# Three edits around the first slots of a scan: B copies later, C products later, and products on zeros on TensorE

## The chip, the cores and the metric

The kernel runs on the 8 cores of one Trainium2 chip. Each core computes two of the 16 images, with no exchange between cores. The metric is device time in microseconds of the slowest core, for one launch. TensorE (PE in the rows) multiplies, VectorE (DVE), ScalarE (ACT) and GpSimd (POOL) work element by element, and SyncE (SP) issues DMAs. TensorE has two clock levels, 1.2 and 2.4 GHz; the profile gives the granted clock as a share of the upper one.

## What is computed

The reference normalises an image in groups, runs a Mamba-like block on three orders of its pixels, adds the result to the image, and adds an attention over neighbourhoods (three window sizes) behind a second normalisation. The part that matters here is the selective scan, cut to its core:

```
xz = u @ in_proj_w.T;  xm, z = split(xz)
xc = silu(conv over 4 taps of xm)
dt, Bm, Cm = parts of xc @ x_proj_w.T;  dt = softplus(dt @ dt_proj_w.T + b)
h  = exp(dt * A) * h + (dt * xc) * Bm      # 1024 steps in sequence, 16 states a channel
y  = sum over states of h * Cm
```

## The kernel before

**Units and tiles.** A unit is one image in one pixel order: 2 x 3 = 6 units (U 0 to 5). A unit has 64 channels of 16 states in two halves of the 1024 steps: 8 tiles of 128 rows and 1024 steps, so 48 tiles (T 0 to 47) in all.

**A tile** takes these steps. TensorE spreads dt over the states ("decay", L1122, or L957 for T 0 and 1) into one of two PSUM places, and ScalarE takes exp(A dt) in place (item "tile", L1396, shown in rows as L1262). TensorE spreads dt x ("input", L1102 or L957) into one PSUM place, and VectorE multiplies it by B (item "tile", L1661). VectorE scans along the steps (L1668). GpSimd multiplies by C (L1824), and after two tiles TensorE sums over the states ("sum", L1139). VectorE's multiplication of tile T >= 6 waits for the sum that frees its place in a ring of six.

**Order.** Each engine works through its own list, in order. `schedule()` writes the five lists: `put` appends items now, on all engines or on those in `on`; `at(slot, ...)` keeps items for the end of slot T on TensorE and, with `lag=1`, one slot later on the others; `finish(T)` appends them. A slot is one tile: decay(T), sum, tile(T), scan(T - 1), input(T + 1), then what `at` kept. An item without work on an engine costs nothing there. Semaphores order the engines against each other.

**Unit 0's start.** TensorE makes in_x, in_z and dt; ScalarE and VectorE turn dt into softplus: "sp_exp" and "sp_log" are ScalarE's (three operations on `hs`, 1 + e and log among them), "sp_max" (L1625) and "sp_fix" (L1631, L1634) VectorE's, and "dtx" (L1639) multiplies by xc. "bc" of unit 0 is four products (L1079): (0, 0) and (0, 1) are the halves of B, copied to `arena` by VectorE (L1618), (0, 2) and (0, 3) those of C, copied by ScalarE. They share two PSUM banks, so (0, 2) waits for the copy of (0, 0) and (0, 3) for that of (0, 1). The item ("bc", 0, 3) stands twice in TensorE's list, ahead of slot 0 and in it; readers wait for the second. decay(1) waits until ScalarE has copied both halves of C. Tiles 0 and 1 take dt and dt x from `hs`; from tile 2 on they come as bf16 parts ("hi", "mid", "lo"; "rest" between them) that a DMA ("stack", L917) rearranges, and input(2) waits for it.

**Slots 1 to 7** also hold unit 1's softplus on VectorE, the variance products of image 1 ("var", L1034), in_z and in_x of unit 2 (L1068), ScalarE's table change and silu in slot 5, and the skip product (L1145) in slot 6.

**Products on zeros.** The item ("warm", n) issues n bf16 products of 96 x 96 by 96 x 512 on a zeroed part of `ys` into the PSUM bank of y, which is used by the first sum (end of slot 5) and by no one between the first sections and then. They have no reader.

```
elif name == "warm":
    if item[1] == 4:
        pe.wait_ge(warm_zeroed, 1)
    for n in range(item[1]):
        nc.tensor.matmul(y_ps[0:C, :], warm[0:C, 0:C], warm[0:C, :], start=True, stop=True)
```

Of the kernel before, what the change touches and what calls it, by code (L numbers as in the profile page):

```python
# [160 lines left out]
def schedule():  # L161
# [4 lines left out]
    def put(*items, on=ENGINES):  # L166
        for engine in on:
            work[engine].extend(items)

    def at(slot, *items, lag=1, on=ENGINES):  # L170

        for engine in on:
            beside.setdefault((engine, slot + lag * (engine != "pe")), []).extend(items)
# [11 lines left out]
    def values(I, size):  # L185
# [13 lines left out]
        ("var", 0, 1), ("xhat", 0, 1), ("flip", 0, 0, 1), ("flip", 0, 1, 1), ("half", 1), conv(1, 9, 12))  # L199
    put(("result", 1, 0), ("result", 1, 1), on=("dve",))  # L200
    put(("in_x01", 0), ("in_x", 0), ("in_x", 1), ("in_z", 0), ("dt", 0), ("in_z", 1), ("dt", 1), ("bc", 0, 0),
        ("bc", 0, 1), ("bc", 1), ("bc", 0, 2), ("bc", 0, 3), ("decay", 0, 0), ("input", 0, 0), on=("pe",))
    put(("silu_table",), ("in_x", 0), ("in_x", 1), ("ln_table",), ("dt", 0), ("sp_exp", 0), ("sp_log", 0), ("dt", 1), ("bc", 1), ("hi", 0, 0), ("bc", 0, 2),
        ("hi", 0, 1), on=("act",))
    put(("in_z", 0), ("in_z", 1), ("flip", 0, 2, None), ("bc", 0, 0), ("bc", 0, 1), ("sp_max", 0), ("sp_fix", 0), ("dtx", 0), on=("dve",))
    put(("xn4", 2), ("bc_store", 1), on=("sp",))
    put(("rest", 0, 0), ("lo", 0, 0), on=("pool",))
    at(0, ("stack", 0), ("bc", 0, 3), ("sp_exp", 1), ("sp_log", 1), lag=0)
# [159 lines left out]
LAG = 4  # L368
PV_LAG = 8
WORK = schedule()  # L370


# [1580 lines left out]
```

## Time and profile before

| | us |
|---|---|
| median of 3 runs | 369.98 (369.09 to 370.4) |
| the profiled execution's own time | 370.33 |
| its span, slowest core (7) | 368.5 |
| its spans, all cores | 361.1 to 368.5 |
| TensorE busy, core 7 | 292.8 (79%) |
| VectorE busy, core 7 | 291.1 (79%) |
| ScalarE busy, core 7 | 212.5 (58%) |

A busy share is a mean over stages: convolutions until about 45 us, the scan until 262 us, attention behind it. Times in the rows are counted from the first instruction of a core. A row of the timeline has its start, its duration (several merged instructions have one), the engine, the line, the operation, out<-in, the shape and the count, and in brackets how long the engine had been idle and whose work ended that.

### The profile page before, as it was taken

What the parts mean: (1) busy time and instruction counts of PE and PEld (TensorE: products, weight loads), DVE (VectorE), ACT (ScalarE), POOL (GpSimd) and SP (SyncE); (2) the same over time, 40 slices, a digit from 0 to 9 for tenths busy, and PEclk for the clock granted to TensorE, in tenths of its full rate; (3) what the DMA queues carried; (4) which work ended last, traced back from release to release, by engine and by line L of the source; (5) the groups of instructions that cost most, each with busy time, mean ns of one, the idle gap of its engine ahead of it and who ended that gap; (6) DMA issues with size and microseconds to landing.
All of it is one profiled execution on the core that took longest, in us unless ns stands there. A gap on an engine that the chain in (4) does not pass through costs nothing.

```text
span 368.5 us, 4786 instructions; the slowest of 8 cores (361.1 to 368.5 us)
## 1 busy us (share of the span) xinstructions
PE 292.8 (79%) x1477; PEld 119.0 (32%) x1477; DVE 291.1 (79%) x546; ACT 212.5 (58%) x450; POOL 204.5 (55%) x185
## 2 busy tenths in 40 slices
PE   5999985778686767668768696589797999997884
PEld 4334321212111111111121121113257757875652
DVE  5734467984999799999989999999744465887883
ACT  1113586447764773684465473265453897886781
POOL 1621002593568847984864597597811767363550
PEclk9999998555865896986685989558995599998999
DMA  7787442722042801450260044000593029700101
GB/s 204 166 58 100 66 66 67 196 83 77 0 63 67 198 3 37 118 115 4 70 141 0 15 108 94 0 0 16 87 119 36 0 47 127 90 3 12 35 2 43
DMA packets 16507, 25.18 MB, mean 68 GB/s; under 512 B 3038, under 2 KB 10768, under 8 KB 16482
## 3 DMA queue, kind: packets, MB, share of 16 engines
q1 hardware_dynamic: 16082, 24.52, 35.5%
q10 hardware_dynamic: 400, 0.35, 0.4%
q8 instruction: 12, 0.20, 0.2%
q14 instruction: 13, 0.11, 0.1%
HBM read 11.88 MB, written 3.57 MB: 42 GB/s over the span
## 4 chain that ended last, share of the span: by engine, by line
PE 41%; DVE 27%; issue 16%; ACT 9%; DMA 5%; ACTq 0%; DVEq 0%; SPq 0%; POOL 0%
DVE hs L1668 10%; PE psum L1025 6%; DVE hs L1661 6%; PE psum L1122 3%; DMA qk_st<-parts 3%; PE psum L1139 3%; PE psum L1226 3%; PE psum L1102 3%; PE psum L1249 2%; PE psum L1181 2%; PE psum L1190 2%; DVE stack L1712 2%; ACT stack L1262 2%; PE psum L1206 2%; PE psum L1068 2%
## 5 line engine op out<-in xcount | busy, mean ns | idle before, releaser
L1824 POOL TENSOR_TENSOR hs<-hs,arena 128x1024 f32<-128x1024 f32 x47 | 111.5, 2371 | 61.8 <-DVE hs L1668 24.5
L1668 DVE TENSOR_TENSOR_SCAN hs<-psum,hs 128x1024 f32<-128x1024 f32 x48 | 109.4, 2279 | 1.1 <-ACT psum L1262 1.1
L1262 ACT ACTIVATE psum<-psum,a_col 128x1024 f32<-128x1024 f32 x48 | 52.0, 1084 | 67.8 <-PE psum L1122 67.5
L1661 DVE TENSOR_TENSOR hs<-psum,arena 128x1024 f32<-128x1024 f32 x48 | 58.2, 1213 | 15.0 <-PE psum L1102 8.5
L1851 POOL TENSOR_TENSOR stack<-stack,rden 128x384 f32<-128x384 f32 (+4 forms) x50 | 36.4, 727 | 36.5 <-DVE rden L1719 36.1
L1122 PE MATMUL psum<-stack,pick_dt 96*128 96x512 bf16 x92 | 36.8, 491 | 22.4 <-DVE hs L1668 22.4
L1102 PE MATMUL psum<-stack,pick_dt 96*128 96x512 bf16 x92 | 37.7, 502 | 15.3 <-DVE hs L1661 11.2
L1262 ACT ACTIVATE stack<-stack,mx 128x192 f32<-128x192 f32 (+4 forms) x100 | 41.2, 414 | 13.9 <-DVE mx L1712 13.8
L1139 PE MATMUL psum<-hs,consts 128*32 128x512 f32 x192 | 34.5, 799 | 0.2 <-DVE hs L1672 0.2
L1712 DVE CUSTOM_DVE_ANT_0 stack<-psum,bias 128x192 f32<-128x192 f32 (+4 forms) x100 | 27.3, 309 | 7.8 <-PE psum L1206 7.2
L1226 PE MATMUL psum<-consts,stack 128*96 128x128 f32 (+4 forms) x164 | 27.6, 285 | 1.7 <-POOL stack L1851 0.7
L775 DVE COPY xz<-psum 96x512 f32<-96x512 f32 (+1 forms) x32 | 21.7, 678 | 7.1 <-PE psum L1226 6.9
L1122 PEld LDWEIGHTS psum<-stack,pick_dt 96*128 96x128 bf16 x92 | 7.4, 110 | 61.1 <-DVE hs L1668 41.1
L1102 PEld LDWEIGHTS psum<-stack,pick_dt 96*128 96x128 bf16 x92 | 7.1, 109 | 56.3 <-DVE hs L1661 30.0
L1190 PE MATMUL psum<-wts,early 96*80 96x32 f32 (+4 forms) x164 | 19.1, 274 | 1.1 <-ACT xseq L1262 0.7
L1226 PEld LDWEIGHTS psum<-consts,stack 128*96 128x96 f32 (+4 forms) x164 | 18.6, 137 | 3.9 <-issue 1.9
L1190 PEld LDWEIGHTS psum<-wts,early 96*80 96x80 f32 (+4 forms) x164 | 18.5, 197 | 2.6 <-ACT xseq L1262 0.8
L1262 ACT ACTIVATION_READ_ACCUMULATOR stack<-stack,mx 128x1 f32 (+3 forms) x100 | 18.8, 188 | 0.0
L1262 ACT ACTIVATE part<-arena 128x512 bf16<-128x512 f32 x20 | 12.3, 624 | 7.5 <-DVE arena L1639 4.5
L830 POOL TENSOR_TENSOR hs<-hs,part 128x512 f32<-128x512 f32 x1 | 1.2, 1156 | 25.2 <-ACT part L1262 25.2
L1719 DVE RECIPROCAL rden<-den 128x2 f32<-128x2 f32 (+3 forms) x50 | 8.0, 161 | 7.0 <-ACT stack L1262 6.8
L1262 ACT ACTIVATE small<-psum,eps 96x1 f32<-96x1 f32 x4 | 1.0, 257 | 19.9 <-PE psum L1003 18.3
(203 smaller groups left out, 529.8 us busy)
## 6 DMA issues: line engine op xcount, KB each, us to landing
arena<-bc_scratch SPq DMA_DIRECT2D x10, 512.0 KB
stack<-part SPq DMA_DIRECT2D x24, 192.0 KB, 3.8
qk_st<-parts SPq DMA_DIRECT2D x12, 192.0 KB, 6.1
hs<-parts SPq DMA_DIRECT2D x12, 192.0 KB, 6.1
xn<-xseq SPq DMA_DIRECT2D x4, 512.0 KB, 6.4
xin<-in_x SPq DMA_DIRECT2D x2, 384.0 KB, 6.8
out<-xin SPq DMA_DIRECT2D x4, 192.0 KB, 2.2
plane_scratch<-plane_scratch SPq DMA_DIRECT2D x2, 332.8 KB
```

Of the source, the lines that this page charges most:

```text
L1025: i = nc.tensor.matmul(conv_ps[I][k], g, mixed[I][:, k, :, x0:x0 + W], start=x0 == 0, stop=x0 == 2)
L1102: i = nc.tensor.matmul(dx_ps[:, columns(h)], pick_dt[:, t // 2, :], stack[:, v, 1, 2 * h + t % 2, :], start=True, stop=True)
L1122: i = nc.tensor.matmul(dt_ps[T % 2][:, columns(h)], pick_dt[:, t // 2, :], stack[:, U % 2, 0, 2 * h + t % 2, :], start=True, stop=True)
L1139: i = nc.tensor.matmul(y_ps[o:o + CB, :], sum_states[:, m, :], hs[:, (U * TILES + 2 * m + g) % RING, columns(h)], start=m == 0, stop=m == ...
L1190: m = nc.tensor.matmul(front[0:nk, index * CB:(index + 1) * CB], positions(xg[:, br, :], br, i, c), v_w[:, br, :], start=True, stop=True)
L1226: m = nc.tensor.transpose(pt_ps[0:nk, bank(I, p), o:o + nq], sc[0:nq, ring(I, p), h, at:at + nk], ident[0:nq, 0:nq])
L1262: return nc.scalar.activation(out, in_, func, **k)
L1661: tt(hs[:, T % RING, :], dx_ps, bc[:, v, 0, :], ALU.mult).then_inc(u_done, 1)
L1668: nc.vector.tensor_tensor_scan(state, dt_ps[T % 2], state, 0.0, ALU.mult, ALU.add).then_inc(scan_done, 1)
L1712: nc.vector.tensor_tensor_reduce(sc[0:nq, r, h, 0:nk], s_ps[0:nq, bank(I, p), h * SEG:h * SEG + nk], bias(br, i, h), -1.0, 3e38, ALU.add, ...
L1824: tt(state, state, bc[:, v, 1, :], ALU.mult).then_inc(hc_done, 1)
L1851: tt(e, e, rden[0:nq, r, :].rearrange("p (h o) -> p h o", o=1).to_broadcast([nq, HEADS, nk]), ALU.mult).then_inc(norm_done, 1)
```

## The change

It has three edits, all in `schedule()`. VectorE copies B's halves behind dtx and no longer ahead of sp_max. TensorE makes (0, 2) behind the first decay and input, makes (0, 3) once, in slot 0, and ScalarE copies (0, 2) in slot 0. Five products on zeros stand ahead of the first decay and at the end of each of the slots 0 to 4.

```
     put(("in_x01", 0), ("in_x", 0), ("in_x", 1), ("in_z", 0), ("dt", 0), ("in_z", 1), ("dt", 1), ("bc", 0, 0),
-        ("bc", 0, 1), ("bc", 1), ("bc", 0, 2), ("bc", 0, 3), ("decay", 0, 0), ("input", 0, 0), on=("pe",))
-    put(... ("dt", 1), ("bc", 1), ("hi", 0, 0), ("bc", 0, 2),
+        ("bc", 0, 1), ("bc", 1), ("warm", 5), ("decay", 0, 0), ("input", 0, 0), ("bc", 0, 2), on=("pe",))
+    put(... ("dt", 1), ("bc", 1), ("hi", 0, 0),
         ("hi", 0, 1), on=("act",))
-    put(("in_z", 0), ("in_z", 1), ("flip", 0, 2, None), ("bc", 0, 0), ("bc", 0, 1), ("sp_max", 0), ("sp_fix", 0), ("dtx", 0), on=("dve",))
+    at(0, ("bc", 0, 2), lag=0, on=("act",))
+    for n in range(5):
+        at(n, ("warm", 5), on=("pe",))
+    put(("in_z", 0), ("in_z", 1), ("flip", 0, 2, None), ("sp_max", 0), ("sp_fix", 0), ("dtx", 0), ("bc", 0, 0), ("bc", 0, 1), on=("dve",))
```

Lines below the diff move down by three. VectorE from the flip to the first multiplication, before (L1618 copies B, L1625 to L1634 are softplus, L1639 is dtx, L1661 is tile 0):

```order
L1611 TENSOR_SCALAR xseq<-early,wts 32x1024
L1618 COPY arena<-psum 128x512 x2
L1625 SCALAR_TENSOR_TENSOR hs<-hs 128x512
L1631 SCALAR_TENSOR_TENSOR hs<-hs 128x512
L1634 TENSOR_TENSOR hs<-hs 128x512
L1639 TENSOR_TENSOR hs<-hs,xz 128x512
L1661 TENSOR_TENSOR hs<-psum,arena 128x1024
```

and the same place after:

```order
L1614 TENSOR_SCALAR xseq<-early,wts 32x1024
L1628 SCALAR_TENSOR_TENSOR hs<-hs 128x512
L1634 SCALAR_TENSOR_TENSOR hs<-hs 128x512
L1637 TENSOR_TENSOR hs<-hs 128x512
L1642 TENSOR_TENSOR hs<-hs,xz 128x512
L1621 COPY arena<-psum 128x512 x2
L1664 TENSOR_TENSOR hs<-psum,arena 128x1024
```

The two copies have moved from the front of the chain to its end. TensorE from B and C of unit 0 to the first product of slot 3, before (xz by qk_st: bc of unit 0; hs by qk_st: decay and input of tiles 0 and 1; stack by pick_dt: those from tile 2 on):

```order
L1079 MATMUL psum<-xz,qk_st 128x512 x2
L1083 MATMUL psum<-xz,wts 32x512 x2
L1079 MATMUL psum<-xz,qk_st 128x512 x2
L957 MATMUL psum<-hs,qk_st 128x512 x6
L1079 MATMUL psum<-xz,qk_st 128x512
L957 MATMUL psum<-hs,qk_st 128x512 x2
L1102 MATMUL psum<-stack,pick_dt 128x512 x2
L1122 MATMUL psum<-stack,pick_dt 128x512 x2
L1102 MATMUL psum<-stack,pick_dt 128x512 x2
L1034 MATMUL psum<-sq,consts 96x512
```

and after:

```order
L1086 MATMUL psum<-xz,wts 32x512 x2
L981 MATMUL psum<-ys 96x512 x5
L960 MATMUL psum<-hs,qk_st 128x512 x4
L1082 MATMUL psum<-xz,qk_st 128x512
L960 MATMUL psum<-hs,qk_st 128x512 x2
L981 MATMUL psum<-ys 96x512 x5
L1082 MATMUL psum<-xz,qk_st 128x512
L960 MATMUL psum<-hs,qk_st 128x512 x2
L1105 MATMUL psum<-stack,pick_dt 128x512 x2
L981 MATMUL psum<-ys 96x512 x5
L1125 MATMUL psum<-stack,pick_dt 128x512 x2
L1105 MATMUL psum<-stack,pick_dt 128x512 x2
```

A group of five (ys by ys) stands ahead of the first decay; those of slots 0 and 1 stand behind input(1) and behind input(2), and the latter is the first L1105. One of the three bc products behind L1086 is gone.

## Rows read from the trace of the kernel before

**Rows 1.** The page's first line.
```profile
span 368.5 us, 4786 instructions; the slowest of 8 cores (361.1 to 368.5 us)
```

**Rows 2.** Spans and mean granted clock of two cores.
```profile
core 5: 361.1 us, clock 0.887
...
core 7: 368.5 us, clock 0.829
```

**Rows 3.** Timeline of core 7, from unit 0's softplus to input(2).
```profile
48.87 0.80 DVE L1611 TENSOR_SCALAR xseq<-early,wts 32x1024 f32<-32x1024 f32 x1
48.90 1.81 ACT L1262 ACTIVATE hs<-hs 128x512 f32<-128x512 f32 x3
...
50.14 1.05 PE L1083 MATMUL psum<-xz,wts 128*32 128x512 f32 x4
50.24 1.29 DVE L1618 COPY arena<-psum 128x512 f32<-128x512 f32 x2 [0.57 <-PE psum L1079]
...
51.57 0.69 DVE L1625 SCALAR_TENSOR_TENSOR hs<-hs 128x512 f32<-128x512 f32 x1
...
53.81 0.69 DVE L1639 TENSOR_TENSOR hs<-hs,xz 128x512 f32<-128x512 f32 x1
...
57.37 1.23 DVE L1661 TENSOR_TENSOR hs<-psum,arena 128x1024 f32<-128x1024 f32 x1 [2.87 <-PE psum L957]
...
64.55 2.28 DVE L1668 TENSOR_TENSOR_SCAN hs<-psum,hs 128x1024 f32<-128x1024 f32 x1
...
65.01 1.01 PE L1102 MATMUL psum<-stack,pick_dt 96*128 96x512 bf16 x2 [2.46 <-DMA stack<-part]
```

**Rows 4.** Timeline of core 5, tile 0 to the scan of tile 1.
```profile
53.87 1.99 PE L957 MATMUL psum<-hs,qk_st 64*128 64x512 f32 x8 [1.22 <-DVE hs L1634]
...
55.97 1.23 DVE L1661 TENSOR_TENSOR hs<-psum,arena 128x1024 f32<-128x1024 f32 x1 [1.51 <-PE psum L957]
...
64.05 2.28 DVE L1668 TENSOR_TENSOR_SCAN hs<-psum,hs 128x1024 f32<-128x1024 f32 x1
```

**Rows 5.** Busy time by stretch, core 7; behind POOL: granted clock, DMA share, GB/s.
```profile
65.00:81.00 16.00, 12.06 (x25) 2.79 (x26) 15.47 (x12) 7.82 (x11) 11.84 (x6) 0.50 0.51 149
81.00:92.00 11.00, 9.50 (x24) 2.57 (x22) 3.96 (x4) 7.69 (x9) 5.24 (x3) 0.50 0.27 72
```

**Rows 6.** Busy time by stretch, core 5 (PE, PEld, DVE, ACT, POOL).
```profile
78.00:82.00 4.00, 4.00 (x16) 0.62 (x12) 2.66 (x2) 2.58 (x3) 3.28 (x3) 0.57 0.00 1
82.00:92.00 10.00, 6.64 (x30) 2.09 (x26) 8.99 (x7) 7.53 (x10) 6.16 (x4) 1.00 0.30 78
```

**Rows 7.** Timeline of core 7, VectorE: tiles 3, 4 (scan), 6, 7, 8 (scan).
```profile
69.08 1.23 DVE L1661 TENSOR_TENSOR hs<-psum,arena 128x1024 f32<-128x1024 f32 x1 [0.53 <-PE psum L1102]
...
78.35 2.28 DVE L1668 TENSOR_TENSOR_SCAN hs<-psum,hs 128x1024 f32<-128x1024 f32 x1
...
84.84 1.23 DVE L1661 TENSOR_TENSOR hs<-psum,arena 128x1024 f32<-128x1024 f32 x1 [3.63 <-PE psum L1139]
...
91.68 1.23 DVE L1661 TENSOR_TENSOR hs<-psum,arena 128x1024 f32<-128x1024 f32 x1 [3.41 <-PE psum L1102]
...
100.11 2.27 DVE L1668 TENSOR_TENSOR_SCAN hs<-psum,hs 128x1024 f32<-128x1024 f32 x1
```

**Rows 8.** Timeline of core 5, VectorE: tiles 4 (scan), 6, 7, 8 (scan).
```profile
77.81 2.27 DVE L1668 TENSOR_TENSOR_SCAN hs<-psum,hs 128x1024 f32<-128x1024 f32 x1
...
82.20 1.23 DVE L1661 TENSOR_TENSOR hs<-psum,arena 128x1024 f32<-128x1024 f32 x1 [1.54 <-PE psum L1139]
...
86.43 1.22 DVE L1661 TENSOR_TENSOR hs<-psum,arena 128x1024 f32<-128x1024 f32 x1 [0.80 <-PE psum L1102]
...
94.86 2.28 DVE L1668 TENSOR_TENSOR_SCAN hs<-psum,hs 128x1024 f32<-128x1024 f32 x1
```

**Rows 9.** Timeline of core 7, TensorE: products on zeros at the start; an input product.
```profile
10.38 2.35 PE L978 MATMUL psum<-ys 96*96 96x512 bf16 x5
...
93.22 0.61 PE L1102 MATMUL psum<-stack,pick_dt 96*128 96x512 bf16 x2
```

More of the change, by code:

```diff
@@ L201, in schedule @@
     put(("in_x01", 0), ("in_x", 0), ("in_x", 1), ("in_z", 0), ("dt", 0), ("in_z", 1), ("dt", 1), ("bc", 0, 0),
-        ("bc", 0, 1), ("bc", 1), ("bc", 0, 2), ("bc", 0, 3), ("decay", 0, 0), ("input", 0, 0), on=("pe",))
-    put(("silu_table",), ("in_x", 0), ("in_x", 1), ("ln_table",), ("dt", 0), ("sp_exp", 0), ("sp_log", 0), ("dt", 1), ("bc", 1), ("hi", 0, 0), ("bc", 0, 2),
+        ("bc", 0, 1), ("bc", 1), ("warm", 5), ("decay", 0, 0), ("input", 0, 0), ("bc", 0, 2), on=("pe",))
+    put(("silu_table",), ("in_x", 0), ("in_x", 1), ("ln_table",), ("dt", 0), ("sp_exp", 0), ("sp_log", 0), ("dt", 1), ("bc", 1), ("hi", 0, 0),
         ("hi", 0, 1), on=("act",))
-    put(("in_z", 0), ("in_z", 1), ("flip", 0, 2, None), ("bc", 0, 0), ("bc", 0, 1), ("sp_max", 0), ("sp_fix", 0), ("dtx", 0), on=("dve",))
+    at(0, ("bc", 0, 2), lag=0, on=("act",))
+    for n in range(5):
+        at(n, ("warm", 5), on=("pe",))
+    put(("in_z", 0), ("in_z", 1), ("flip", 0, 2, None), ("sp_max", 0), ("sp_fix", 0), ("dtx", 0), ("bc", 0, 0), ("bc", 0, 1), on=("dve",))
     put(("xn4", 2), ("bc_store", 1), on=("sp",))
```

## The prediction

> **What bounds the kernel now.** I read the spans of the cores first. They run from 361.1 to 368.5 us [rows 1], the slowest core sets the time, and the mean granted clock goes with it: 0.887 on core 5, 0.829 on core 7 [rows 2]. The profiled execution took 370.33 us, so 1.83 us lie around the slowest span; the median of the runs shown is 369.98, 0.35 below it. I sum against 370.33.
>
> Next, where do cores 5 and 7 part? I followed the scans on VectorE. The scan of tile 1 begins at 64.55 us on core 7 and 64.05 on core 5 [rows 3, 4]; that of tile 8 at 100.11 and 94.86 [rows 7, 8]. So of the 7.4 us between the two spans 5.25 are there before tile 8, and 4.75 of them arise between tiles 1 and 8. The two cores do the same work; the clock differs. On core 7 TensorE is granted 0.50 of full speed, its lower level of 1.2 GHz, from 65 to 92 us [rows 5]; core 5 has 0.57 from 78 to 82 us and then 1.00, the upper level of 2.4 GHz [rows 6].
>
> Does VectorE care? From the scan of tile 1 to that of tile 4 it does not: 13.80 us on core 7 (64.55 to 78.35), 13.76 on core 5 (64.05 to 77.81) [rows 3, 4, 7, 8], and VectorE is busy 15.47 of the 16 us from 65 to 81 [rows 5]. After tile 4 it does. It waits 3.63 us for the first sum over states (L1139) and 3.41 us for the input product of tile 7 on core 7; on core 5 these waits are 1.54 and 0.80 us [rows 7, 8]. That is the stage in which the clock is paid for. Ahead of it the first scans hang on one chain: softplus on VectorE, products of decay and input on TensorE, multiplication of tile 0.
>
> **The change part by part.** *The two B copies move behind dtx.* On core 7 they take 1.29 us from 50.24, and sp_max starts right behind at 51.57 [rows 3]. Its own inputs are there sooner: the flip ends at 48.87 + 0.80 = 49.67, and the first of three ScalarE operations that began at 48.90 and take 0.60 each ends at 49.5. So sp_max can start at about 49.7. From its start to the end of dtx is 53.81 + 0.69 - 51.57 = 2.93 us, hence dtx ends at 52.6 in place of 54.5, and the copies at 52.6 + 1.3 = 53.9.
>
> *Five products ahead of the first decay.* The last product of bc(1) ends at 51.2 [rows 3]. Two bf16 products of 512 columns take 0.61 us at clock 1.00 and 1.01 at 0.50 [rows 9, 3]; each further one adds about 0.21 or 0.42, so five take 0.61 + 3 x 0.21 = 1.2 us at the upper level; at the program's start five of these same products took 2.35 us [rows 9], which fits the lower one. They end at 52.4, when dt, 0.7 us ahead of dtx, has been there since 51.9: a loss of 0.5. Decay and input of tile 0 take 1.99 us together on core 5 [rows 4], so they end at 54.4, with the copies done at 53.9. Tile 0's multiplication moves from 57.37 to about 54.45 on core 7 and from 55.97 on core 5.
>
> *From tile 0 to the scan of tile 1* it is 7.18 us on core 7 (57.37 to 64.55) and 8.08 on core 5 (55.97 to 64.05) [rows 3, 4]. ScalarE's changed queue has both C copies between mid of unit 0 and sp_exp of unit 1, and the product of bc(0, 3) stands behind the five of slot 0, so I take the longer: 54.45 + 8.08 = 62.5. **Gain: 2.0 us on core 7, 1.5 on core 5**; with 7.18 it would be 0.9 more, with ScalarE in the way some 1 us less. The store of unit 0's parts hangs on the same VectorE operation and moves by about as much, so the product that waits for its DMA moves from 65.01 to 63.0.
>
> *One bc(0, 3) product disappears* (it ran twice) and bc(0, 2) moves; both lie in TensorE idle time, and C is first read by GpSimd, which has its own wait for unit 1's dt. I cost both at nothing; without that cover each is 1 us of TensorE.
>
> *Five products at the end of slots 0 to 4.* Slot 0's run while VectorE does rest, scan and multiplication: hidden. Those of slot 1 stand behind input(2), which waits for the DMA of the parts: TensorE sat idle 2.46 us there [rows 3], and still will. I expect the clock to fall there as it does now. At the lower level slot 1 would be input 1.0, five products 2.1, decay 0.85, and input(3) would end at 63.0 + 1.0 + 2.1 + 0.85 + 1.0 = 68.0; VectorE, 13.8 us from scan 1 to scan 4, would want it at 66.8 (scan 1 until 64.8, 1.2 for tile 2, 0.7 for dtx). It waits 0.53 us for it now [rows 7], so the new loss is 0.7 us; if the clock does not fall the old wait goes, a gain of 0.5. Slots 2 to 4 keep TensorE full at the lower level: 12.06 us busy of 16 now [rows 5] plus four times 2.1. A full TensorE is what stood ahead of the rise on core 7 at 92 us (9.50 busy of 11 in that stretch, [rows 5]). So I take one fall and a quick recovery: **cost 0.4 us**, with -0.5 and +0.9 as ends.
>
> The Trainium skill's page "TensorE: Matmul & The Clock Gate" (Part 1, "What's actually happening") says that activity releases the throttle and that idleness brings it back. By that rule products in a row that waits for a DMA are no help against this fall, and a full queue right behind it is; by it alone the cost would be the +0.7 above, and the trace agrees in direction (2.46 us idle, then 0.50).
>
> *Tiles 5 and 6 at the upper level.* From the scan of tile 4 to the multiplication of tile 7: 91.68 - 78.35 = 13.33 us on core 7, 86.43 - 77.81 = 8.62 on core 5 [rows 7, 8]. If the clock is up when slot 5 begins, core 7 takes core 5's figure: **gain 4.7 us on core 7, 0 on core 5** (a little more on both, as core 5 was at 0.57 until 82 us). No products are added there; the sums, the variance product and the skip keep TensorE busy 6.64 of 10 us at clock 1.00 on core 5 [rows 6].
>
> *Sum on core 7:* 2.0 - 0.4 + 4.7 = 6.3 us, so 362.2. On core 5: 1.5 - 0.4 = 1.1, so 360.0. The others lie between; cores with another history after tile 8 differ by 2 us there (268.4 us from 100.11 to the end on core 7, 266.2 from 94.86 on core 5). The slowest of eight I put a little above core 7's figure, at 362.5: 6.0 less than 368.5, and the time is 370.33 - 6.0 = **364.3 us**.
>
> **The rivals.** *A, slower: the zeros do not lift the clock.* If products on zeros count for nothing, or the low level lasts for another reason, slots 1 to 4 carry 4 x 2.1 = 8.4 us more of TensorE in a stretch with 3.9 us idle [rows 5]: 4.5 us late at tile 5, against 2.0 won ahead: 370.33 + 2.5 = 372.8. It decides if the granted clock is still 0.50 at the end of slot 4. For it: in the rows the clock rose behind products on data only, and five products on zeros at the start took the slow 2.35 us. Against it: those at the start had small products among them and stopped early. By the page's rule above, which speaks of how busy the engine was, zeros would count and this rival falls; no run here shows that yet.
>
> *B: the clock is up in slots 1 to 4 and falls again in slots 5 and 6.* Nothing is added where VectorE waits. Then the front's 2.0 us and about 0.5 remain: 367.8. For it: core 5 itself is at 0.57 from 78 to 82 us [rows 6].
>
> *C: the front's gain is eaten.* With ScalarE's copies in the way (1 us), the slot 1 loss at its end (0.9) and the clock as before, nothing is left: 370.2.
>
> **How the numbers follow.** Forecast 0.58, B 0.20, A 0.13, C 0.09. The forecast's own span is 361.5 (no fall, and the longer front gain) to 367. To hold 8 in 10 the range takes in B and most of C: 361.5 to 370.2; A and the outer ends stay out. 0.3% is 1.1 us, about what a measurement of this kernel can tell from no change: faster than that 0.77 (forecast and B), within 0.10 (C and the edge of B), slower 0.13 (A).
>
> **What would show it.** In the changed profile: sp_max near 49.7 and tile 0's multiplication near 54.5 us; the scan of tile 1 near 62.5; granted clock 1.00 from about 69 us to the start of tile 7; VectorE's waits ahead of tiles 6 and 7 at 1.5 and 0.8 us or less on every core; the scan of tile 8 at 93 to 95 us on all. Wrong would be a clock at 0.50 through slots 2 to 4, tile 0 later than 55.5, or a gain at tile 8 that is lost again behind it.

## The result, and the profile after

The changed kernel takes 366.74 us (median of 9 executions, 364.47 to 368.02), the kernel before 369.39 beside it (9, 368.58 to 370.40). The ratio is 0.9918 with a 95% interval of 0.9893 to 0.9943: 2.1 to 4.0 us faster, where 6.0 were forecast. The forecast time, 364.3, lies 2.4 us below the measured one; the range (361.5 to 370.2) holds it, but it is wide: 366.74 lies nearer to rival B's 367.8 than to the forecast. Of the 3.4 us by which the gain falls short, 0.9 are the base: the forecast counted from one execution of 370.33 us. The ratios and the means over executions further down leave out those in the chip's slower state (4 of 12 in products_only, 2 of 9 in ahead, 2 of 12 in late_first, 1 of 5 in late_var); the medians leave out none.

The profiled execution took 366.74 us. The spans of its cores (first the page's first line, then some rows by core) answer to [rows 1, 2]:

```profile
span 364.9 us, 4841 instructions; the slowest of 8 cores (360.8 to 364.9 us)
```

```profile
core 4: 364.9 us, clock 0.881
core 5: 361.6 us, clock 0.891
...
core 7: 362.9 us, clock 0.887
```

Core 7 went from 368.5 to 362.9 us and from a clock of 0.829 to 0.887. Core 5 became 0.5 us longer, and the slowest is now core 4. One core's span is not the time: the mean of the eight spans went from 364.7 to 362.4 us in the two profiled executions.

The front, on VectorE of core 7 (start, duration, line, operation, tiles; the changed kernel's lines are three higher). It answers to [rows 3]:

```profile
47.35 0.69 DVE L1618 COPY xz<-psum 128x512 f32<-128x512 f32 x1 [2.29 <-PE psum L1063]
...
51.03 0.69 DVE L1628 SCALAR_TENSOR_TENSOR hs<-hs 128x512 f32<-128x512 f32 x1
...
53.89 1.28 DVE L1621 COPY arena<-psum 128x512 f32<-128x512 f32 x2
55.77 1.23 DVE L1664 TENSOR_TENSOR hs<-psum,arena 128x1024 f32<-128x1024 f32 x1 [0.60 <-PE psum L960]
...
63.78 2.29 DVE L1671 TENSOR_TENSOR_SCAN hs<-psum,hs 128x1024 f32<-128x1024 f32 x1
...
68.97 1.22 DVE L1664 TENSOR_TENSOR hs<-psum,arena 128x1024 f32<-128x1024 f32 x1 [1.19 <-PE psum L1105]
```

On core 7 this execution's front began later, ahead of all that the change touches (over the eight cores the first copy of z lies at 45.97 to 48.15 us before, at 46.35 to 47.78 after). The first copy of z (47.35) tells by how much; before, the same core had

```profile
46.02 0.69 DVE L1615 COPY xz<-psum 128x512 f32<-128x512 f32 x1 [2.29 <-PE psum L1060]
```

so 1.33 us are to be taken off each start above. From that copy to tile 0's multiplication it was 57.37 - 46.02 = 11.35 us and is 55.77 - 47.35 = 8.42; to the scan of tile 1, 18.53 and 16.43.

TensorE in the same stretch, and later by its busy time (PE, PEld, DVE, ACT, POOL; then granted clock, DMA share, GB/s):

```profile
64.09 1.01 PE L1105 MATMUL psum<-stack,pick_dt 96*128 96x512 bf16 x2 [1.74 <-DMA stack<-part]
64.89 2.34 PE L981 MATMUL psum<-ys 96*96 96x512 bf16 x5
```

```profile
65.00:70.00 5.00, 5.00 (x13) 2.12 (x12) 3.81 (x4) 1.88 (x3) 3.42 (x2) 0.50 0.70 172
70.00:78.00 8.00, 6.75 (x27) 2.67 (x25) 8.00 (x7) 5.04 (x8) 5.16 (x4) 0.97 0.54 162
78.00:81.00 3.00, 2.76 (x16) 0.66 (x16) 3.00 (x3) 1.88 (x3) 2.47 (x2) 1.00 0.01 2
81.00:84.00 3.00, 0.28 (x4) 0.00 (x0) 2.63 (x3) 2.99 (x4) 2.35 (x1) 1.00 0.52 124
84.00:88.00 4.00, 3.93 (x7) 1.46 (x8) 0.84 (x1) 2.32 (x4) 2.89 (x2) 0.57 0.36 104
```

The clock falls in the 1.74 us wait for the DMA, TensorE is busy with products on zeros and on data for all of the next 5 us at the lower level, and the upper level comes back at 70, where [rows 5] have 0.50 up to 92. But it falls again at 84, behind 3 us in which TensorE does almost nothing. In this stage the forecast fails:

```profile
80.22 1.07 PE L1142 MATMUL psum<-hs,consts 128*32 128x512 f32 x8
84.07 2.02 PE L1037 MATMUL psum<-sq,consts 96*96 96x512 f32 x2 [2.79 <-ACT xz L1265]
85.89 1.06 PE L1125 MATMUL psum<-stack,pick_dt 96*128 96x512 bf16 x2
86.74 1.41 PE L1148 MATMUL psum<-xz,d_diag 128*128 128x512 f32 x2
```

```profile
81.00 1.28 ACT L1287 ACT_TABLE_LOAD   x1
82.29 1.15 ACT L1265 ACTIVATE xz<-xz 128x512 f32<-128x512 f32 x2
83.35 0.67 ACT L1265 ACTIVATE xz<-psum,wts 128x512 f32<-128x512 f32 x1
```

```profile
78.20 2.27 DVE L1671 TENSOR_TENSOR_SCAN hs<-psum,hs 128x1024 f32<-128x1024 f32 x1
...
81.42 1.22 DVE L1664 TENSOR_TENSOR hs<-psum,arena 128x1024 f32<-128x1024 f32 x1 [0.37 <-PE psum L1142]
...
88.62 1.23 DVE L1664 TENSOR_TENSOR hs<-psum,arena 128x1024 f32<-128x1024 f32 x1 [3.78 <-PE psum L1105]
...
97.05 2.27 DVE L1671 TENSOR_TENSOR_SCAN hs<-psum,hs 128x1024 f32<-128x1024 f32 x1
```

The wait of tile 6 is gone (0.37 us in place of 3.63 [rows 7]). The next item in TensorE's order is var(1, 1), image 1's second variance product. It writes the one PSUM bank that the front items still share, and that bank holds in_x(2) until ScalarE has read it: behind a table load and two silu, at 84.0. Behind var(1, 1) stand decay(6), skip and input(7), and so VectorE waits 3.78 us for tile 7. The wait was there before the change, on all eight cores. It was 1.50 to 1.75 us on the six whose sum(0, 0) took 1.68 to 1.94 us. On cores 2 and 6 that sum took 1.06 and 1.07, the wait was 2.37 and 2.40, var(1, 1) took 2.02, and tile 7 came 6.76 and 7.73 us behind tile 6. Core 2 before the change:

```profile
86.31 2.02 PE L1034 MATMUL psum<-sq,consts 96*96 96x512 f32 x2 [2.37 <-ACT xz L1262]
```

Now all eight have the short sum, wait 2.79 us and need 7.20 from tile 6 to tile 7. The clock falls within 0.1 us of the end of that wait on four cores, and 0.6 to 0.8 us after it, in var(1, 1), on the other four.

In the following table the time is cut at seven starts on VectorE, in us; each figure is the mean over the eight cores of a profiled execution. "Front" runs from the first copy of z to tile 0's multiplication; the last two columns are scan 8 to scan 47 and scan 47 to the end.

| kernel | front | to scan 1 | to scan 4 | to tile 6 | to tile 7 | to scan 8 | to scan 47 | end |
|---|---|---|---|---|---|---|---|---|
| before | 10.17 | 7.97 | 13.77 | 5.24 | 5.83 | 8.43 | 158.6 | 107.9 |
| changed | 8.42 | 8.01 | 13.86 | 3.01 | 7.20 | 8.43 | 158.5 | 107.8 |
| front_only | 8.14 | 7.87 | 13.78 | 5.44 | 4.75 | 8.43 | 158.5 | 107.7 |
| products_only | 10.00 | 8.08 | 14.26 | 3.20 | 6.16 | 8.43 | 158.4 | 108.3 |
| fill5 | 8.42 | 8.01 | 13.88 | 2.98 | 5.51 | 8.43 | 158.3 | 108.1 |
| late_var | 8.42 | 8.01 | 13.91 | 3.03 | 3.34 | 8.99 | 158.3 | 108.7 |
| ahead | 8.42 | 8.01 | 13.33 | 2.98 | 6.58 | 8.43 | 157.7 | 109.1 |
| late_ahead | 8.42 | 8.01 | 13.33 | 2.98 | 3.33 | 8.95 | 158.1 | 109.2 |
| late_nofill | 8.14 | 7.87 | 13.79 | 4.32 | 3.34 | 8.77 | 158.7 | 108.1 |
| late_first | 8.42 | 8.01 | 13.80 | 6.43 | 3.34 | 8.40 | 160.3 | 109.2 |
| late_slots | 8.14 | 7.87 | 14.48 | 3.04 | 3.34 | 8.99 | 157.6 | 109.2 |
| before_late | 10.00 | 8.08 | 13.76 | 4.68 | 3.34 | 8.42 | 160.8 | 108.3 |

The change gives 1.75 us in the front and 2.23 ahead of tile 6, and loses 1.37 at tile 7: 2.6 in sum. In the front, core 7 was alone with 11.35 us before; the other seven had 10.0 and gain 1.6.

### The profile page after: what moved, and what is told of

It reads as the page before. It is cut to its first block, busy times and chain, and to the rows that moved or that the text cites. A ratio compares the mean times of both kernels' runs of the same rounds, so it can differ in the third digit from the quotient of the medians.

```text
span 364.9 us, 4841 instructions; the slowest of 8 cores (360.8 to 364.9 us)
## 1 busy us (share of the span) xinstructions
PE 285.7 (78%) x1505; PEld 120.2 (33%) x1505; DVE 291.9 (80%) x546; ACT 212.1 (58%) x450; POOL 204.6 (56%) x185
## 4 chain that ended last, share of the span: by engine, by line
PE 39%; DVE 25%; issue 16%; ACT 10%; DMA 8%; POOL 0%; SPq 0%; ACTq 0%; DVEq 0%
DVE hs L1671 10%; PE psum L1028 7%; DVE hs L1664 5%; PE psum L1229 3%; PE psum L1125 3%; DMA qk_st<-parts 3%; DMA stack<-part 2%; PE psum L1184 2%; PE psum L981 2%; PE psum L1252 2%; PE psum L1142 2%; ACT psum L1265 2%; PE psum L1209 2%; DVE stack L1715 2%; PE psum L1105 2%
## 5 line engine op out<-in xcount | busy, mean ns | idle before, releaser
L1827 POOL TENSOR_TENSOR hs<-hs,arena 128x1024 f32<-128x1024 f32 x47 | 111.5, 2372 | 58.3 <-DVE hs L1671 20.0
L1125 PE MATMUL psum<-stack,pick_dt 96*128 96x512 bf16 x92 | 33.0, 446 | 25.8 <-DVE hs L1671 25.8
L1105 PE MATMUL psum<-stack,pick_dt 96*128 96x512 bf16 x92 | 32.5, 440 | 16.3 <-DVE hs L1664 13.9
L1142 PE MATMUL psum<-hs,consts 128*32 128x512 f32 x192 | 31.7, 737 | 0.9 <-DVE hs L1675 0.7
L1125 PEld LDWEIGHTS psum<-stack,pick_dt 96*128 96x128 bf16 x92 | 6.6, 103 | 59.9 <-DVE hs L1671 44.9
L1105 PEld LDWEIGHTS psum<-stack,pick_dt 96*128 96x128 bf16 x92 | 6.4, 102 | 53.4 <-DVE hs L1664 32.8
L981 PE MATMUL psum<-ys 96*96 96x512 bf16 x41 | 14.8, 505 | 0.0
L833 POOL TENSOR_TENSOR hs<-hs,part 128x512 f32<-128x512 f32 x1 | 1.2, 1156 | 23.6 <-ACT part L1265 23.6
```

Of the source, the lines that this page charges most:

```text
L1105: i = nc.tensor.matmul(dx_ps[:, columns(h)], pick_dt[:, t // 2, :], stack[:, v, 1, 2 * h + t % 2, :], start=True, stop=True)
L1125: i = nc.tensor.matmul(dt_ps[T % 2][:, columns(h)], pick_dt[:, t // 2, :], stack[:, U % 2, 0, 2 * h + t % 2, :], start=True, stop=True)
L1142: i = nc.tensor.matmul(y_ps[o:o + CB, :], sum_states[:, m, :], hs[:, (U * TILES + 2 * m + g) % RING, columns(h)], start=m == 0, stop=m == ...
L1827: tt(state, state, bc[:, v, 1, :], ALU.mult).then_inc(hc_done, 1)
```

## The experiments

Each was measured beside the kernel before. "Mean core" is the mean of all cores' spans over its executions, "slowest" the mean of the longest span of each; the kernel before has the lowest and highest of its three sets. Time and slowest core can differ from the mean core: one core of eight with a bad history sets the time.

| kernel | time | ratio to before, 95% | mean core | slowest |
|---|---|---|---|---|
| before | 368.66 to 369.89 | 1 | 364.5 to 365.3 | 367.2 to 368.1 |
| changed | 366.74 | 0.9918 [0.9893, 0.9943] | 362.5 | 364.6 |
| front_only | 369.19 | 0.9976 [0.9952, 1.0000] | 363.0 | 366.8 |
| products_only | 370.61 | 1.0033 [1.0012, 1.0055] | 364.7 | 369.0 |
| fill5 | 366.50 | 0.9915 [0.9890, 0.9940] | 362.0 | 365.0 |
| late_var | 364.20 | 0.9840 [0.9814, 0.9866] | 359.5 | 361.8 |
| late_again | 363.54 | 0.9838 [0.9805, 0.9872] | 359.4 | 361.4 |
| ahead | 366.63 | 0.9915 [0.9888, 0.9942] | 361.8 | 364.7 |
| late_ahead | 364.55 | 0.9870 [0.9842, 0.9897] | 359.6 | 362.9 |
| late_nofill | 367.08 | 0.9933 [0.9907, 0.9959] | 361.9 | 365.3 |
| late_first | 367.50 | 0.9980 [0.9951, 1.0009] | 363.0 | 366.4 |
| late_slots | 364.22 | 0.9874 [0.9843, 0.9905] | 359.9 | 362.6 |
| before_late | 368.71 | 0.9990 [0.9968, 1.0013] | 363.8 | 366.9 |

**front_only** is the changed kernel without its products:

```
-        ... ("bc", 1), ("warm", 5), ("decay", 0, 0), ...
+        ... ("bc", 1), ("decay", 0, 0), ...
-    for n in range(5):
-        at(n, ("warm", 5), on=("pe",))
```

> The changed kernel without its products: unit 0's B and C in the new order, and nothing on zeros. Front theory (the order brings 1.75 us ahead of the first scan, the products bring only the rest): tile 0's multiplication 8.4 us after in_z(0)'s copy on all cores instead of 10.2, and everything from scan 1 to tile 7's multiplication as in the kernel before (24.8 us in the mean over the cores); time about 1.7 us under the kernel before, near 367.7. Rival (the front's gain is lost again before tile 7, the products carry the 2.65 us): 369.4, with scan 1 to tile 7 near 26.6.

The front's gain is there, 2.0 us, and not lost before tile 7: scan 1 to tile 7 is 23.97 us in the mean. The mean core falls by 2.1, as the front theory has it, but the time by about 0.9 only. The products also cost a little: with them the front is 0.28 us longer and the way to scan 1 0.14.

**products_only** is the kernel before with the products alone (the four lines above the other way round, on the old order).

> The order of the kernel before, with the five products on zeros ahead of the first decay and in slots 0 to 4. Front theory: the front stays at 10.2 us, scan 1 to tile 7 goes from 24.8 to 24.1 (TensorE at its upper level for sum(0,0), the longer wait at tile 7), so 0.8 us under the kernel before, near 368.6. Rival 1 (the products carry the gain): 366.8. Rival 2 (the products stand in the way of input(2) and of the decays and bring nothing): 369.4 to 370.2.

Scan 1 to tile 7 is 23.6 us, 1.2 less than before, and the time is 0.3% longer: rival 2's side, with a stage that is shorter still than the front theory has it. The slowest cores make the difference: cores 0, 1 and 4 of the profiled execution (366.8 to 367.3 us) lose 0.5 to 0.9 us to cores 3, 5 and 7 from scan 1 to scan 4, where they lie at the lower level for 6.8 us and those three for 3.4, about 2 ahead of tiles 6 and 7, and 1 to 2 behind scan 8. So neither half of the change is worth the whole.

**fill5** keeps TensorE busy in the wait for ScalarE:

```
+    at(5, ("fill", 10), on=("pe",))
     at(5, ("var", 1, 1))
...
+                elif name == "fill":
+                    pe.wait_ge(scan_done, 5)
+                    for n in range(item[1]):
+                        nc.tensor.matmul(dt_ps[0][0:C, 0:HALF], warm[0:C, 0:C], warm[0:C, :], start=True, stop=True)
```

> The changed kernel with ten more products on zeros in slot 5, between sum(0,0) and var(1,1), written to the bank that decay(6) overwrites: TensorE is busy while it waits for ScalarE to read in_x(2). Clock theory (the 2.8 us wait lets the clock fall to its lower level, and var(1,1), decay(6), skip and input(7) then take twice their time): granted clock 1.00 through slot 6, tile 6's to tile 7's multiplication from 7.20 to about 5.2 us, time near 364.7. Rival (ScalarE's table load, two silu and in_x(2) alone set tile 7's start): 7.2 stays and the time is 366.7, or up to 0.3 more for products that run past the wait.

TensorE and VectorE of its core 7 (lines nine higher than before's), and TensorE's busy time:

```profile
80.51 2.36 PE L987 MATMUL psum<-ys 96*96 96x512 bf16 x10
83.36 1.10 PE L1043 MATMUL psum<-sq,consts 96*96 96x512 f32 x2 [0.50 <-ACT xz L1271]
...
85.59 0.59 PE L1111 MATMUL psum<-stack,pick_dt 96*128 96x512 bf16 x2
```

```profile
80.72 1.22 DVE L1670 TENSOR_TENSOR hs<-psum,arena 128x1024 f32<-128x1024 f32 x1
...
86.22 1.23 DVE L1670 TENSOR_TENSOR hs<-psum,arena 128x1024 f32<-128x1024 f32 x1 [2.09 <-PE psum L1111]
```

```profile
84.00:88.00 4.00, 4.00 (x21) 1.33 (x19) 1.91 (x3) 3.65 (x5) 2.91 (x2) 1.00 0.29 87
```

The stage goes as the clock theory says: level 1.00 behind the wait, var(1, 1) in 1.10 us in place of 2.02, and 5.5 us from tile 6 to tile 7 on all eight cores. VectorE still waits 2.09 us, since var(1, 1) can't begin before ScalarE has read. So of the 7.20 us, 1.7 are the fallen clock and 2.2 the wait itself; 3.34 is what VectorE's own scan and multiplication need (late_var, next). The time did not follow. In the profiled execution the mean span is 1.7 us below the changed kernel's, over all executions 0.6, and the cores came to lie further apart (357 to 365 us). The expectation missed there.

**late_var** takes the wait away by order:

```
-    at(5, ("var", 1, 1))
+    at(6, ("var", 1, 1), lag=0)
```

> The changed kernel with image 1's second variance product, var(1,1), one slot later on TensorE (behind input(7) instead of ahead of decay(6)); ScalarE reads it at the same place as before. Wait theory (TensorE's in-order wait for ScalarE's read of in_x(2) is what tile 7 pays for): tile 6's to tile 7's multiplication from 7.20 to about 3.5 us, the length of a scan and a multiplication, time near 363.0. Rival (the wait only moves: ScalarE's reading of var(1,1) now holds up the exponential of tile 7, or the clock falls one slot later): tile 7 to scan 8 longer by 2 us or more, time 365 to 367.

The same two engines on its core 7:

```profile
81.22 1.06 PE L1142 MATMUL psum<-hs,consts 128*32 128x512 f32 x8
82.22 0.60 PE L1125 MATMUL psum<-stack,pick_dt 96*128 96x512 bf16 x2
82.66 1.02 PE L1148 MATMUL psum<-xz,d_diag 128*128 128x512 f32 x2
83.71 0.60 PE L1105 MATMUL psum<-stack,pick_dt 96*128 96x512 bf16 x2
85.08 1.10 PE L1037 MATMUL psum<-sq,consts 96*96 96x512 f32 x2 [0.76 <-ACT xz L1265]
```

```profile
82.42 1.23 DVE L1664 TENSOR_TENSOR hs<-psum,arena 128x1024 f32<-128x1024 f32 x1 [0.57 <-PE psum L1142]
83.56 2.28 DVE L1671 TENSOR_TENSOR_SCAN hs<-psum,hs 128x1024 f32<-128x1024 f32 x1
85.76 1.20 DVE L1664 TENSOR_TENSOR hs<-psum,arena 128x1024 f32<-128x1024 f32 x1
87.46 2.29 DVE L1671 TENSOR_TENSOR_SCAN hs<-psum,hs 128x1024 f32<-128x1024 f32 x1 [0.50 <-ACT psum L1265]
```

Sum, decay, skip and input follow each other at the upper level, tile 7 stands right behind the scan, 3.34 us on every core. What moved is small: ScalarE reads var(1, 1) ahead of tile 7's exponential, and that scan waits 0.50 us. The time is 5.9 us below the kernel before and the mean core 3.0 below the changed kernel. late_again is the same kernel once more:

> The changed kernel with var(1,1) behind input(7) and all its products once more, for a narrower interval and on the same chip as the other three. Wait theory: 364.2 again, 2.5 us under the changed kernel. Rival (the four executions of the first time were lucky): 365.5 or more.

It gave 363.54 us, 0.9838 of the kernel before: faster than both kernels, and the interval lies wholly below the changed kernel's.

**ahead** fills the first wait, that of input(2) for its DMA:

```
         if T:
             put(("decay", U, t))
+        if T == 1:
+            put(("warm", 7), on=("pe",))
```

> The changed kernel with seven more products on zeros in slot 1 ahead of input(2), in the 1.7 us in which TensorE waits for the stack's DMA. In the changed kernel the clock fell in that wait on cores 1, 4, 6 and 7 and not on 0, 2, 3 and 5. Clock theory: it falls on none; scan 1 to scan 4 13.33 us on all eight cores instead of 14.28 to 14.46 on four, scan 4 to tile 6's multiplication 2.78 instead of 3.2; tile 7 unchanged (7.20). Mean of the cores' spans 0.75 us less, time 365.3 to 366.2. Rival (input(2) comes later by what the seven run over, and the slowest core is made elsewhere): time 366.7 or more, with the phases shorter all the same or not.

Its core 7, where the clock fell before:

```profile
62.03 1.71 PE L983 MATMUL psum<-ys 96*96 96x512 bf16 x7
63.76 0.59 PE L1107 MATMUL psum<-stack,pick_dt 96*128 96x512 bf16 x2
```

```profile
64.00:70.00 6.00, 4.86 (x21) 2.22 (x20) 5.90 (x5) 2.40 (x4) 4.43 (x2) 1.00 0.50 128
```

The clock stays up and 13.33 us stand on all eight cores, as forecast. Tile 6 came late on core 0 alone (4.37 us). Tile 7, forecast at 7.20, took 5.50 to 7.20 by core, though TensorE waited 2.79 us for ScalarE on seven of them. On cores 2 and 3 the clock did not fall behind that wait (1.00 until 92 us), var(1, 1) took 1.10 us and tile 7 came after 5.5: fill5's figure, with nothing put into the wait. The mean core gains the 0.75 us, the time nothing: the slowest core is made elsewhere, which is the rival's result. In the profiled execution three cores have 110.9 to 111.5 us from scan 47 to the end, where the others have 107.2 to 109.3.

**late_ahead** has both edits.

> Both edits on the changed kernel: var(1,1) behind input(7), and seven products on zeros ahead of input(2). If the two waits are separate causes, the phases add: scan 1 to scan 4 13.33, to tile 6 2.78, to tile 7 3.34 on every core, the mean of the cores' spans 0.75 us under that of the kernel with var(1,1) late alone (359.5), time near 362.8. Rival (a steady early part only shifts where the clock falls later): phases as said, time 363.6 or more.

Phases as said but for one core's tile 6 (4.42 us); mean core and time as late_var within the intervals. That is the rival's figure: the steadier early part brought the time nothing more.

**late_nofill** has the late var(1, 1) and the new order, and no products.

> var(1,1) behind input(7) and the new order of the front, but no product on zeros at all. Clock theory (the products keep slots 1 to 5 at the upper level, and with the wait gone that shows): scan 1 to tile 7 is 13.8 + 5.4 + 3.4 = 22.6 us, against 20.3 with the products; time 2 us or more above the kernel with the products and late var(1,1) (363.6), near 366. Rival (with the wait gone the tiles are paced by VectorE and the level does not matter): 13.8 + 3.0 + 3.4, time 363.6 to 364.

3.34 us to tile 7, so the order alone takes that wait away. But without products scan 4 to tile 6 is 4.32 us in the mean (6.39 on core 6), and the time is 367.08, some 3 us over late_var. With the wait gone, the products are worth more than half of what is won.

**late_first** and **late_slots** ask which products. The first keeps those ahead of the first decay and of slot 0, the second those of slots 1 to 4:

```
late_first:  at(0, ("warm", 5), on=("pe",))          in place of the loop
late_slots:  no ("warm", 5) ahead of ("decay", 0, 0); for n in range(1, 5)
```

> The changed kernel with var(1,1) late, and products on zeros only ahead of the first decay and in slot 0 (ten of the thirty). Clock theory (the products behind input(2) and in slots 2 to 4 bring the level up again after the wait for the stack): without them scan 1 to scan 4 13.8 us, scan 4 to tile 6's multiplication 4.3 in the mean as without any product, time near 367. Rival (the ten ahead of the wait are what counts): 3.0 and a time near 364.

> The changed kernel with var(1,1) late, and products on zeros only in slots 1 to 4 (twenty of the thirty). Clock theory: the front at 8.1 us as without products, the clock at the lower level when slot 1 begins on all cores (14.4 us to scan 4), the level up by slot 3; scan 4 to tile 6's multiplication 3.2, tile 7 3.34, time near 364. Rival (once fallen in the front the level comes back too late): scan 4 to tile 6 over 4 us, time 366 to 367.

Core 0 of late_first, then of late_slots, by stretch:

```profile
70.00:84.00 14.00, 11.20 (x30) 2.31 (x29) 10.36 (x9) 8.89 (x12) 9.69 (x5) 0.53 0.53 134
```

```profile
70.00:84.00 14.00, 12.15 (x50) 4.07 (x48) 13.54 (x11) 9.80 (x14) 10.04 (x6) 0.97 0.49 131
```

The ten ahead of the DMA wait bring nothing: the clock falls in the wait and stays low through slots 1 to 5, and scan 4 to tile 6 is 6.43 us, even above late_nofill's; why it is above is not shown. The twenty behind it bring it back, and late_slots is as good as late_var (364.22, overlapping intervals). The front is 0.4 us shorter without the first ten and slots 1 to 3 0.6 longer, which cancels.

**before_late** is the kernel before with the one line of late_var.

> The kernel before with that one edit: var(1,1) behind input(7), no other change. Wait theory (the wait for ScalarE's read of in_x(2) was there before the change too): tile 6's to tile 7's multiplication 3.34 us on all cores, instead of 4.22 to 7.74; mean of the cores' spans 2 us less than before, time 366.5 to 368. Rival (in the kernel before the lower level in slots 5 and 6 sets tile 7, not the wait): 4 us or more remain, time 369 or more.

The stage did what the wait theory says (3.34 us on all cores, 2.5 less), the time nothing (0.9990; the mean core 0.8 us less than in its own set of the kernel before). Here a gain is given back and the trace shows where: scan 8 to scan 47 is 2.2 us longer, and on five cores the step from scan 14 to scan 15 is 8.2 us, on the other three 5.4 to 5.9, as on all cores of the kernel before and the changed one (4.8 to 5.9). TensorE at that step, on core 2, then on core 1 (whose clock stays up):

```profile
117.53 0.59 PE L1102 MATMUL psum<-stack,pick_dt 96*128 96x512 bf16 x2
120.53 1.97 PE L1068 MATMUL psum<-xn,wts 128*64 128x512 f32 x4 [2.40 <-ACT xz L1262]
...
123.40 1.94 PE L1139 MATMUL psum<-hs,consts 128*32 128x512 f32 x8
125.26 1.03 PE L1102 MATMUL psum<-stack,pick_dt 96*128 96x512 bf16 x2
```

```profile
120.28 1.08 PE L1068 MATMUL psum<-xn,wts 128*64 128x512 f32 x4 [2.41 <-ACT xz L1262]
```

VectorE on core 2 waits for the input product at the end of this:

```profile
126.39 1.23 DVE L1661 TENSOR_TENSOR hs<-psum,arena 128x1024 f32<-128x1024 f32 x1 [4.81 <-PE psum L1102]
```

It is the same figure as at tile 7, one unit later: in_z(3) waits for ScalarE's read of in_x(3) behind a table load. After 2.40 us the clock is down on core 2, after 2.41 it is not on core 1. The step of 8.2 us also stands on two cores of late_nofill and four of late_first.

**front_again** is front_only once more, for a trace with a slow core in it.

> The new order alone once more, for its trace: in 11 of its 12 executions one core had a span of 365 us or more at a granted clock of 0.83 to 0.87, and the profiled one was the twelfth. Theory (without the products the clock falls in the first slots at times that differ from core to core, and one of eight pays): the slowest core has the longest scan 4 to tile 7, 11 us or more, and lies longer at the lower level up to tile 8. Rival: its early phases are like the other cores' and it loses its 3 to 5 us after scan 8.

Both halves hold, on different cores. Core 4 (365.3 us, clock 0.846) has the longest scan 4 to tile 7, 11.9 us, and lies at the lower level from 62 to 83 us; core 1 (365.2) has an early part as the others, and 111.0 us behind scan 47 where the other seven have 107.2 to 108.5. No single place makes the slowest core in this execution.

## Why the prediction was right and where it was wrong

**The front: right.** Less the 1.33 us, sp_max starts at 49.7 us (forecast 49.7), tile 0's multiplication at 54.44 (54.45), the scan of tile 1 at 62.45 (62.5). The gain at scan 1 is 2.1 us on core 7 for the 2.0 forecast, and 1.65 on core 5 for 1.5. The moved and dropped bc products cost nothing that the trace shows.

**Products on zeros lift the clock: right, and rival A falls.** TensorE busy 5.00 of 5.00 us in the row from 65 to 70 and 0.97 after it, and late_slots against late_first shows that they do it. Without any products (late_nofill) the last stretch at the lower level ahead of tile 6 ends at 74.6 to 82.7 us on the eight cores, with the twenty of late_slots at 68.1 to 70.9. The page "TensorE: Matmul & The Clock Gate" of the Trainium skill (Part 1, "What's actually happening") says that activity opens the throttle; the trace agrees, with those figures. Ahead of the wait they are no help (late_first), unless they fill it (ahead).

**Slot 1's cost: right at both ends.** Where the clock falls (cores 1, 4, 6, 7) scan 1 to scan 4 is 14.3 to 14.5 us, 0.5 to 0.7 more than before, and tile 3 waits 1.19 us for 0.53 (core 7); where it doesn't fall, it is 13.33, 0.4 less. The forecast had +0.7 and -0.5.

**"Tiles 5 and 6 at the upper level": the step that failed.** It said "If the clock is up when slot 5 begins, core 7 takes core 5's figure: gain 4.7 us on core 7, 0 on core 5". The clock was up. Scan 4 to tile 7 is 88.62 - 78.20 = 10.42 us on core 7, not 8.62: a gain of 2.9, and core 5 lost 1.4 (its span is 361.6, for the 360.0 of its sum). VectorE waits 0.37 and 3.78 us ahead of tiles 6 and 7, for 1.5 and 0.8 or less, and the scan of tile 8, forecast at 93 to 95 us on all cores, begins at 94.5 to 97.6. Core 5's figure was no floor. It held the same wait for ScalarE, hidden in part under a slow sum (core 5, before):

```profile
80.13 1.93 PE L1139 MATMUL psum<-hs,consts 128*32 128x512 f32 x8
83.56 1.10 PE L1034 MATMUL psum<-sq,consts 96*96 96x512 f32 x2 [1.50 <-ACT xz L1262]
```

At the upper level the sum takes 1.07 us, the wait grows from 1.50 to 2.79, and at its end or in the product behind it the clock falls, which on core 5 it had not. fill5 has the stage with the clock held: 2.98 + 5.51 = 8.5 us, core 5's figure; late_var has it without the wait: 6.4. The trace of the kernel before names ScalarE as the releaser of that product and has the whole course on cores 2 and 6; the forecast took one core's figure and went by "busy 6.64 of 10" instead. Rival B, the clock falling again in slots 5 and 6, is half of what happened: its 367.8 lacks what tile 6 gained.

**The slowest core: mis-sized.** "A little above core 7's figure, at 362.5" was core 7 itself (362.9, of 362.2 forecast); the slowest is core 4, 364.9. It loses about 3 us behind scan 47, at

```profile
330.00:337.00 7.00, 7.00 (x40) 4.44 (x39) 3.88 (x19) 3.83 (x17) 2.30 (x4) 0.54 0.06 16
```

in the attention, on a core where 1.00 was granted from 288.6 to 329.6 and 0.50 from there to 336.4; its way from scan 47 to the end is 110.42 us, 107.35 to 107.59 on the other seven. In the changed kernel's executions the slowest core lies 2.0 us above the mean, before 2.6 to 3.0. Core 7's own sum came near (5.6 us for 6.3) but for another reason: scan 8 to the end was 2.5 us shorter on it, which no step had forecast, against a start 1.3 us later and the 1.8 that tile 7 lacked. That agreement is luck.

**What stays open.** Why the clock falls on one core in a wait that another gets through is not settled; nor was the move of in_z(3), and of its like in later units, out of the wait for ScalarE tried. That the spread behind scan 8 ate the gain of fill5 and ahead is read from the spans, not from the trace of every execution.

## What to carry to other kernels

A core that is faster at some stage is no floor for the others: look in its rows, and in those of the other cores, for the wait that a slow engine hides; here a faster sum brought it out (1.50 to 2.79 us). TensorE paid twice for waiting at the head of its list, 2.2 us for the wait and 1.7 for the level behind it; moving the waiting item behind the work that was ready took 3.0 us off the mean core, filling the gap 0.6. Where one of eight cores sets the time, judge an edit by its stage, by the mean of the spans and by the slowest, as they can say three things.

## What the runs showed of the hardware

Waits of nearly one length have different ends: TensorE waited 1.69 us for the DMA on core 0 of the changed kernel and 1.58 on core 6, and the clock fell on core 6 only; 2.40 and 2.41 us in before_late, and it fell after the shorter one; 2.79 us for ScalarE on cores 2 and 7 of ahead, and it fell in the product behind that wait on core 7 and not on core 2. At the step from scan 14 to scan 15 a fall is worth 2.3 to 2.9 us in before_late, and kernels that differ only in their first 90 us differed in whether it came there (five of eight cores in before_late, none of sixteen in the two traces of late_var). And a busier TensorE at the upper level is not all gain: with the work done sooner, var(1, 1) found the bank still taken, waited 2.79 us where it had waited 1.50, and took 2.02 us on core 7, 1.10 on core 5 before.
